# An attention loop of a graph network: block-2 scores and one VectorE step moved in their queues

## The chip, the cores and the metric

The kernel runs on one core of a Trainium2 chip. The metric is the device time of one execution in microseconds (us). Five engines with a queue each take part: TensorE (PE in the profile; PEld is its weight load), VectorE (DVE), ScalarE (ACT), GpSimd (POOL) and SyncE (SP), which issues most DMAs. Each works off its own instructions in the order in which they are written, and they wait for each other at semaphores.

## The reference, cut to what matters

A layer of graph attention on 384 nodes, then a mixture of eight experts. The part that the change touches is the attention of 16 heads of 64 columns:

```python
q2 = (q @ wiq.T + biq).reshape(N, H, D).transpose(1, 0, 2)
k2 = (k @ wik.T + bik).reshape(N, H, D).transpose(1, 0, 2)
v2 = (v @ wiv.T + biv).reshape(N, H, D).transpose(1, 0, 2)
scores = jnp.einsum('hnd,hmd->hnm', q2, k2) * scale + mask[None]
attn = jax.nn.softmax(scores, axis=-1)
out = jnp.einsum('hnm,hmd->hnd', attn, v2)
out = out.transpose(1, 0, 2).reshape(N, OUT_F)
return out @ wo.T + bo
```

With N = 384, H = 16, D = 64. Everything is in float32; for the large products each operand is split into a high and a low part (q_hi and q_lo, t_hi and t_lo, hi and lo of the weights) and three products are added.

## The kernel before, in words

The program has stages: normalisation of x; six projections (k, q, v, each twice); attention; the output projection with the router; then the experts, whose weights stream in. The order on every engine is written out by hand, as one function per engine, and nothing reorders it.

**Tiling of the attention.** Heads are taken in eight pairs (`PAIRS`), nodes in three blocks of 128 rows (`NT`), numbered i = 0, 1, 2. One loop on each engine runs p = 0 to 8; a pass of it is called round p here. In round p the kernel finishes pair p and prepares pairs p + 1 and p + 2.

**What happens to a block of scores**, in the order of the data:
- `scores(p, i)` (TensorE, matmuls at L1272) writes block i of both heads into one of two pairs of PSUM banks, chosen by the parity of n = 3p + i. So it waits (`score_max`) until the maxima of the block before the last, n - 2, were taken.
- `maxima(p, i)` (VectorE, L878) adds the mask, writes `pr` and takes the row maximum, one instruction a head (and a short one that reads the accumulator).
- `exps(p, i)` (ScalarE, L617) takes the exponentials of both heads and the row sums.
- `inverse(p, i)` (VectorE, L884) is the reciprocal of the sums.
- Normalisation of `pr`: blocks 0 and 1 on GpSimd (L497), block 2 on VectorE in `normalise_last(p)` (two instructions, L890).
- `turn(p, a)` (TensorE, L1289) transposes the nine 128x128 tiles of head a, three columns of three, into PSUM banks. The first column of `turn(p, 0)` waits for the normalisations. Each column waits until the bank that it overwrites was copied.
- The copies of the turned columns to `at`: four a round on ScalarE (`at_act_copy`, L646), two on VectorE (`at_dve_copy`, L922).
- `attend(p, j)` (TensorE, L1300) multiplies with the values and sums in one bank.
- The sum goes to `t_hi` on ScalarE (L660, which signals `o_hi_done`) and, behind it, what is left to `t_lo` on VectorE (L945, `o_lo_done`). The next pair's `attend` waits for `t_lo`, since there is only one bank for the sum.

**Order in round p, before.**
- TensorE: `turn(p, 0)`, `attend(p - 1, 0..2)`, `turn(p, 1)`, `scores(p + 2, 0..2)`.
- VectorE: `maxima(p + 1, 1)` with `inverse(p + 1, 0)` between its heads, copy, `maxima(p + 1, 2)`, `inverse(p + 1, 1)`, `inverse(p + 1, 2)`, `normalise_last(p + 1)`, `maxima(p + 2, 0)`, copy, `t_lo` of pair p - 1.
- ScalarE: copy, `exps(p + 1, 1)`, `exps(p + 1, 2)`, copy, copy, `t_hi` of pair p - 1, copy, `exps(p + 2, 0)`.
- GpSimd: the four normalisations of a pair, as their reciprocals come.

Weights come as 1 MiB chunks by SyncE (`raw<-in_wg`, `raw<-in_wf`); ScalarE writes hi (L581) and VectorE lo (L778). SyncE loads the residual rows and the rows of biases only when the scores of all pairs are done (`score_ready` at 48), and the first expert chunk behind them waits for the lo split of chunk 25 (`split_lo(OUT_LAST - 2)` in round 7). GpSimd adds a bias to the residual (L490) once that has landed.

Of the kernel before, what the change touches and what calls it, by code (L numbers as in the profile page):

```python
# [40 lines left out]
NT = N // P  # L41
# [4 lines left out]
PAIRS = HEADS // 2  # L46
# [60 lines left out]
def gnn_ffn(nc, x, src, dst, ety, srcb, dstb, ew, wg, bcols, bo, lng, lnb, lnbc_in, rw, egc, ebc, wf, b1, b2, be, out):  # L107
    ctx = ExitStack()
    with ctx:
# [658 lines left out]
        def _(dve):  # L768
# [7 lines left out]
            def split_lo(c):  # L776
                dve.wait_ge(hi_done, c + 1)
                dve.tensor_tensor(lo[SLOT[c]][:, :], raws[RAW[c]], f32(hi[SLOT[c]][:, :]), ALU.subtract).then_inc(lo_done, 1)  # L778
# [92 lines left out]
            def maxima(p, i, heads=(0, 1)):  # L871

                if p >= 3 and i == 0:
                    dve.wait_ge(p_turned, 6 * (p - 2))
                for a in heads:
                    n = NT * p + i
                    dve.wait_ge(score_ready, 2 * n + a + 1)
                    dve.tensor_tensor_reduce(out=pr[:, p % 3, a, i, :], in0=SCORES[n % 2][a][:, 0:N], in1=mask8[:, i, :],  # L878
                                             scale=-SCALE8, scalar=BIG, op0=ALU.add, op1=ALU.min,
                                             accum_out=negmax[:, p % 3, i, a:a + 1]).then_inc(score_max, 1)  # L880

            def inverse(p, i):
                dve.wait_ge(exp_done, 2 * (NT * p + i + 1))
                ins = dve.reciprocal(rinv[:, p % 3, i, :], rsum[:, p % 3, i, :])  # L884
                ins.then_inc(inverse_last if i == NT - 1 else inverse_ready, 1)

            def normalise_last(p):
                dve.wait_ge(inverse_last, p + 1)
                for a in range(2):
                    dve.tensor_scalar(pr[:, p % 3, a, NT - 1, :], pr[:, p % 3, a, NT - 1, :], rinv[:, p % 3, NT - 1, a:a + 1], None,  # L890
                                      ALU.mult).then_inc(normalised_last, 1)
# [25 lines left out]
            def at_dve_copy(m):  # L917
                dve.wait_ge(p_turned, m + 1)
                p, n = m // 6, m % 6
                if p and n >= 2:  # L920
                    dve.wait_ge(attended, NT * (p - 1) + (n - 2) % NT + 1)
                dve.tensor_copy(at[:, m % 8, :], TURNED[m % 3][:, 0:N]).then_inc(at_dve, 1)  # L922

            for p in range(PAIRS + 1):
                if p == 0:
                    inverse(1, 1)
                elif p + 1 < PAIRS:
                    maxima(p + 1, 1, (0,))
                    inverse(p + 1, 0)
                    maxima(p + 1, 1, (1,))  # L930
                if p < PAIRS:
                    at_dve_copy(6 * p + 1)
                if p + 1 < PAIRS:
                    maxima(p + 1, 2)
                    if p:
                        inverse(p + 1, 1)
                    inverse(p + 1, 2)
                    normalise_last(p + 1)
                if p + 2 < PAIRS:
                    maxima(p + 2, 0)  # L940
                if p < PAIRS:
                    at_dve_copy(6 * p + 4)
                if p >= 1:
                    dve.wait_ge(o_hi_done, p)
                    dve.scalar_tensor_tensor(out=t_lo[:, p - 1, :], in0=SUMMED[:, 0:N], scalar=gbias[:, 5, p - 1:p], in1=f32(t_hi[:, p - 1, :]),  # L945
                                             op0=ALU.add, op1=ALU.subtract).then_inc(o_lo_done, 1)
                if p == PAIRS - 1:
                    split_lo(OUT_LAST - 2)
            split_lo(OUT_LAST - 1)
            split_lo(OUT_LAST)  # L950
            split_lo(GNN_CHUNKS)
# [253 lines left out]
        def _(pe):  # L1205
# [58 lines left out]
            def scores(p, i):  # L1264

                n, tok = NT * p + i, slice(i * P, (i + 1) * P)
                if n >= 2:
                    pe.wait_ge(score_max, 2 * (n - 1))
                for step, (s, m) in enumerate(((0, 0), (0, 1), (1, 0))):
                    for a in range(2):  # L1270
                        rows = slice(HD * a, HD * (a + 1))
                        ins = pe.matmul(SCORES[n % 2][a][:, 0:N], (q_hi, q_lo)[s][rows, p, tok], (k_hi, k_lo)[m][rows, p, :],  # L1272
                                        start=step == 0, stop=step == 2)
                        if step == 2:
                            ins.then_inc(score_ready, 1)
# [59 lines left out]
            scores(1, 0)  # L1335
            half(11, (6, 7))
            scores(1, 1)
            scores(1, 2)
            for p in range(PAIRS + 1):
                if p < PAIRS:  # L1340
                    turn(p, 0)
                if p >= 1:
                    for j in range(NT):
                        attend(p - 1, j)
                if p < PAIRS:
                    turn(p, 1)
                if p + 2 < PAIRS:
                    for i in range(NT):
                        scores(p + 2, i)

            def router_turn(t, ks):
# [228 lines left out]
```

## Time and profile before

| | us |
|---|---|
| device time, median of 3 runs (518.59 to 519.07) | 518.99 |
| the profiled execution, its own time | 518.99 |
| its span in the profile | 517.2 |
| TensorE busy | 482.4 |
| VectorE busy | 382.4 |
| ScalarE busy | 274.1 |
| GpSimd busy | 171.6 |

The attention loop takes from 220.6 (first transposes) to 276.6 (first matmul of the output projection). The profile's views used below are: the table of stretches (busy time of each engine between two points of time, and the granted clock of TensorE, where 1.00 is full speed), and the timelines (start, duration, engine, line, operation, what is written from what, how many alike in a row, and in brackets how long the engine sat idle before it and who ended that). Times are from the start of the span. VectorE's and ScalarE's instructions overlap at their ends, so a step from start to start is shorter than a duration.

### The profile page before, as it was taken

Reading aid. Unit: us, or ns where it says so; the run is one execution under the profiler, and the core shown is the slowest. Engines: PE = TensorE matmul, PEld = TensorE weight load, DVE = VectorE, ACT = ScalarE, POOL = GpSimd, SP = SyncE. Lnnn points to the kernel's source line nnn. Section 1 sums busy time; section 2 is a strip of 40 time slices with the busy share of each in tenths; the row PEclk is TensorE's granted clock in tenths of the full one; section 3 lists DMA queues with packets and bytes.
Section 4 is the critical chain, followed back from the end, with each engine's and each line's share of the span. In section 5 each row is a group of like instructions: output and inputs, shape, how many; then the busy total and the mean of one; then the engine's idle time right before and its main releaser. Section 6 shows DMA issues by size and latency. Waiting matters only on the chain.

```text
span 517.2 us, 6811 instructions
## 1 busy us (share of the span) xinstructions
PE 482.4 (93%) x2599; PEld 414.2 (80%) x2599; DVE 382.4 (74%) x616; ACT 274.1 (53%) x382; POOL 171.6 (33%) x152
## 2 busy tenths in 40 slices
PE   8999999999999999978899999588999999999984
PEld 8999999999999987755656788467887787877772
DVE  4858989955353342478877987787898898898985
ACT  4725142423433243378785035249769669669531
POOL 5000543764645200456765532420201000000561
PEclk9999999999999999999999998579999999999988
DMA  8489655442424532200055733685788989987553
GB/s 294 161 307 376 167 196 220 164 163 86 148 93 164 169 122 81 81 1 2 1 168 217 284 123 122 207 308 209 303 324 362 398 330 403 352 302 323 182 182 124
DMA packets 21073, 106.33 MB, mean 206 GB/s; under 512 B 4864, under 2 KB 5248, under 8 KB 11312
## 3 DMA queue, kind: packets, MB, share of 16 engines
q1 hardware_dynamic: 15472, 91.53, 47.2%
q0 software_dynamic: 3696, 7.96, 4.8%
q10 hardware_dynamic: 1872, 6.39, 3.7%
q8 instruction: 21, 0.34, 0.3%
q14 instruction: 12, 0.10, 0.1%
HBM read 98.97 MB, written 6.91 MB: 205 GB/s over the span
## 4 chain that ended last, share of the span: by engine, by line
PE 58%; DVE 22%; ACT 10%; DMA 4%; issue 4%; POOL 0%; SPq 0%; DVEq 0%; ACTq 0%; POOLq 0%
PE ps L1209 45%; DVE lo L778 11%; ACT hi L581 4%; ACT xg L695 3%; PE ps L1289 3%; PE ps L1272 3%; PE ps L1300 2%; DMA raw<-in_wg 2%; PE ps L1317 2%; DVE eqt L861 1%; PE ps L1369 1%; DVE pr L878 1%; ACT pr L617 1%; DMA raw<-in_wf 1%; DMA xg<-z_rows,slot_tok 1%
## 5 line engine op out<-in xcount | busy, mean ns | idle before, releaser
L778 DVE TENSOR_TENSOR lo<-raw,hi 128x2048 fp32r<-128x2048 f32 x70 | 161.4, 2328 | 40.4 <-ACT hi L581 40.2
L581 ACT ACTIVATE hi<-raw 128x2048 fp32r<-128x2048 f32 x70 | 131.8, 1913 | 59.0 <-PE ps L1209 46.2
L466 POOL DMA_INDIRECT mask_rows<-colf,bits x48 | 63.1, 1315 | 90.9 <-DVE bits L869 43.6
L497 POOL TENSOR_SCALAR pr<-pr,small 128x384 f32<-128x384 f32 x32 | 40.4, 1275 | 57.8 <-DVE small L884 57.8
L1209 PE MATMUL ps<-xt_hi,lo 128*128 128x384 f32 x176 | 59.1, 336 | 0.0
L1209 PE MATMUL ps<-xt_hi,hi 128*128 128x384 f32 x176 | 59.1, 336 | 0.0
L1209 PE MATMUL ps<-xt_lo,hi 128*128 128x384 f32 x176 | 59.1, 336 | 0.0
L1209 PE MATMUL ps<-hi,xg_hi 128*128 128x512 f32 x128 | 52.0, 406 | 5.7 <-DVE lo L778 3.9
L1209 PE MATMUL ps<-lo,xg_hi 128*128 128x512 f32 x128 | 51.1, 400 | 0.0
L1209 PE MATMUL ps<-hi,xg_lo 128*128 128x512 f32 x128 | 51.1, 399 | 0.0
L1209 PE MATMUL ps<-t_hi,hi 128*128 128x384 f32 x128 | 43.1, 337 | 0.8 <-DVE t_lo L820 0.8
L1209 PE MATMUL ps<-t_hi,lo 128*128 128x384 f32 x128 | 43.0, 336 | 0.0
L1209 PE MATMUL ps<-t_lo,hi 128*128 128x384 f32 x128 | 43.0, 336 | 0.0
L1209 PE MATMUL ps<-hi,t_hi 128*128 128x512 f32 x96 | 39.8, 414 | 0.0
L1209 PE MATMUL ps<-hi,t_lo 128*128 128x512 f32 x96 | 37.9, 395 | 0.0
L1209 PE MATMUL ps<-lo,t_hi 128*128 128x512 f32 x96 | 37.9, 394 | 0.0
L617 ACT ACTIVATE pr<-pr,small 128x384 f32<-128x384 f32 x48 | 29.0, 607 | 14.4 <-DVE small L878 14.4
L1209 PEld LDWEIGHTS ps<-hi,xg_hi 128*128 128x128 f32 x128 | 24.6, 192 | 12.8 <-DVE lo L778 5.4
L525 POOL CAST selx<-sels 128x128 fp32r<-128x128 f32 x8 | 4.4, 551 | 87.3 <-PE ps L1209 86.5
L1209 PEld LDWEIGHTS ps<-xt_hi,lo 128*128 128x128 f32 x176 | 33.1, 188 | 0.0
L1209 PEld LDWEIGHTS ps<-xt_hi,hi 128*128 128x128 f32 x176 | 33.1, 188 | 0.0
L1209 PEld LDWEIGHTS ps<-xt_lo,hi 128*128 128x128 f32 x176 | 33.1, 188 | 0.0
(218 smaller groups left out, 966.8 us busy)
## 6 DMA issues: line engine op xcount, KB each, us to landing
raw<-in_wf SPq DMA_DIRECT2D x42, 1024.0 KB, 7.8
raw<-in_wg SPq DMA_DIRECT2D x28, 1024.0 KB, 4.9
xfb<-in_wf SPq DMA_DIRECT2D x6, 1024.0 KB, 7.2
src_i<-in_srcb ACTq DMA_DIRECT2D x4, 768.0 KB, 3.9
dst_i<-in_dstb ACTq DMA_DIRECT2D x4, 768.0 KB, 7.8
y_rows<-y SPq DMA_DIRECT2D x6, 512.0 KB, 3.0
xin<-in_x SPq DMA_DIRECT2D x3, 512.0 KB, 4.3
xres<-in_x SPq DMA_DIRECT2D x3, 512.0 KB, 4.2
```

Source lines behind the costliest of these rows:

```text
L466: pool.indirect_dma_start(out=mbuf[:, :], out_offset=bass.IndirectOffsetOnAxis(ap=bits[:, 1, g:g + 1], axis=0), in_=colf[:, 5, g:g + 1], i ...
L497: pool.tensor_scalar(pr[:, p % 3, a, i, :], pr[:, p % 3, a, i, :], rinv[:, p % 3, i, a:a + 1], None, ALU.mult).then_inc(normalised, 1)
L581: act.activation(hi[SLOT[c]][:, :], raws[RAW[c]], ACT.Copy).then_inc(hi_done, 1)
L617: act.activation(pr[:, p % 3, a, i, :], pr[:, p % 3, a, i, :], ACT.Exp, scale=-1.0, bias=negmax[:, p % 3, i, a:a + 1], accum_out=rsum[:, p ...
L695: ins = act.activation(xg[:, par, k * P:(k + 1) * P], B[5 + a][:, (k % 4) * P:(k % 4 + 1) * P], ACT.Identity, scale=egb[:, 0, e, k:k + 1], ...
L778: dve.tensor_tensor(lo[SLOT[c]][:, :], raws[RAW[c]], f32(hi[SLOT[c]][:, :]), ALU.subtract).then_inc(lo_done, 1)
L861: ins = dve.scalar_tensor_tensor(out=eqt[:, j % 2, 0:width], in0=keyb[:, j * P:j * P + width], scalar=colf[:, 2, g:g + 1], in1=later[:, 0: ...
L1209: ins = pe.matmul(o, a[s], b[m], start=first and n == 0, stop=last and n == 2)
L1272: ins = pe.matmul(SCORES[n % 2][a][:, 0:N], (q_hi, q_lo)[s][rows, p, tok], (k_hi, k_lo)[m][rows, p, :], start=step == 0, stop=step == 2)
L1289: ins = pe.transpose(TURNED[m % 3][:, i * P:(i + 1) * P], pr[:, p % 3, a, i, j * P:(j + 1) * P], ident[:, :])
L1300: ins = pe.matmul(SUMMED[HD * a:HD * (a + 1), 0:N], val[:, j, cut], at[:, m % 8, :], start=j == 0, stop=j == NT - 1)
L1317: ins = pe.matmul(banks(0)[b][:, 0:N], weight(0, k, slice(b * P, (b + 1) * P))[s], (xt_hi, xt_lo)[m][:, k, :], start=n == 0 and k == 0, st ...
```

## The change

Two blocks of code are put in another order; no instruction is added or removed.

```diff
@@ VectorE, the loop over p @@
                     maxima(p + 1, 2)
                     if p:
                         inverse(p + 1, 1)
-                    inverse(p + 1, 2)
-                    normalise_last(p + 1)
-                if p + 2 < PAIRS:
-                    maxima(p + 2, 0)
-                if p < PAIRS:
-                    at_dve_copy(6 * p + 4)
                 if p >= 1:
                     dve.wait_ge(o_hi_done, p)
                     dve.scalar_tensor_tensor(out=t_lo[:, p - 1, :], in0=SUMMED[:, 0:N], scalar=gbias[:, 5, p - 1:p], in1=f32(t_hi[:, p - 1, :]),
                                              op0=ALU.add, op1=ALU.subtract).then_inc(o_lo_done, 1)
+                if p + 1 < PAIRS:
+                    inverse(p + 1, 2)
+                    normalise_last(p + 1)
+                if p < PAIRS:
+                    at_dve_copy(6 * p + 4)
                 if p == PAIRS - 1:
                     split_lo(OUT_LAST - 2)
+                if p + 2 < PAIRS:
+                    maxima(p + 2, 0)
@@ TensorE @@
             scores(1, 1)
-            scores(1, 2)
             for p in range(PAIRS + 1):
                 if p < PAIRS:
                     turn(p, 0)
+                if p + 1 < PAIRS:
+                    scores(p + 1, 2)
                 if p >= 1:
                     for j in range(NT):
                         attend(p - 1, j)
                 if p < PAIRS:
                     turn(p, 1)
                 if p + 2 < PAIRS:
-                    for i in range(NT):
+                    for i in range(2):
                         scores(p + 2, i)
```

On TensorE the scores of block 2 go from the end of a round to behind the first transposes of the next. One round of the loop before, from `turn(p, 0)` (L1289) over `attend` (L1300) and `turn(p, 1)` to the scores of blocks 0, 1 and 2 (L1272):

```order
L1289 MATMUL ps<-ident,pr 128x128 x9
L1300 MATMUL ps<-at,val 64x384 x6
L1289 MATMUL ps<-ident,pr 128x128 x9
L1272 MATMUL ps<-k_hi,q_hi 128x384 x2
L1272 MATMUL ps<-k_lo,q_hi 128x384 x2
L1272 MATMUL ps<-k_hi,q_lo 128x384 x2
L1272 MATMUL ps<-k_hi,q_hi 128x384 x2
L1272 MATMUL ps<-k_lo,q_hi 128x384 x2
L1272 MATMUL ps<-k_hi,q_lo 128x384 x2
L1272 MATMUL ps<-k_hi,q_hi 128x384 x2
L1272 MATMUL ps<-k_lo,q_hi 128x384 x2
L1272 MATMUL ps<-k_hi,q_lo 128x384 x2
```

The same round in the changed kernel, where the lines stand one further down:

```order
L1290 MATMUL ps<-ident,pr 128x128 x9
L1273 MATMUL ps<-k_hi,q_hi 128x384 x2
L1273 MATMUL ps<-k_lo,q_hi 128x384 x2
L1273 MATMUL ps<-k_hi,q_lo 128x384 x2
L1301 MATMUL ps<-at,val 64x384 x6
L1290 MATMUL ps<-ident,pr 128x128 x9
L1273 MATMUL ps<-k_hi,q_hi 128x384 x2
L1273 MATMUL ps<-k_lo,q_hi 128x384 x2
L1273 MATMUL ps<-k_hi,q_lo 128x384 x2
L1273 MATMUL ps<-k_hi,q_hi 128x384 x2
L1273 MATMUL ps<-k_lo,q_hi 128x384 x2
L1273 MATMUL ps<-k_hi,q_lo 128x384 x2
```

The three rows of block 2 stand behind the first nine transposes, and belong to pair p + 1 instead of p + 2.

On VectorE, in the second half of a round before: the second head's maximum of block 2 (L878), the reciprocals of blocks 1 and 2 (L884), the normalisation of block 2 (L890), the maxima of block 0, the copy (L922) and t_lo (L945):

```order
L878 ISA pr,small<-ps,mask 128x384
L878 ISA small 128x1
L884 RECIPROCAL small<-small 128x2 x2
L890 TENSOR_SCALAR pr<-pr,small 128x384 x2
L878 ISA pr,small<-ps,mask 128x384
L878 ISA small 128x1
L878 ISA pr,small<-ps,mask 128x384
L878 ISA small 128x1
L922 COPY at<-ps 128x384
L945 SCALAR_TENSOR_TENSOR t_lo<-ps,gbias,t_hi 128x384
```

The same place in the changed kernel, where t_lo is at L939:

```order
L878 ISA pr,small<-ps,mask 128x384
L878 ISA small 128x1
L884 RECIPROCAL small<-small 128x2
L939 SCALAR_TENSOR_TENSOR t_lo<-ps,gbias,t_hi 128x384
L884 RECIPROCAL small<-small 128x2
L890 TENSOR_SCALAR pr<-pr,small 128x384 x2
L922 COPY at<-ps 128x384
L878 ISA pr,small<-ps,mask 128x384
L878 ISA small 128x1
L878 ISA pr,small<-ps,mask 128x384
L878 ISA small 128x1
```

t_lo moved from the end to between the two reciprocals, and the copy to ahead of the maxima of block 0. ScalarE's and GpSimd's instructions stand in the same order as before.

## Rows read from the trace of the kernel before

**Rows 1.** Table of stretches: two rounds' neighbourhoods, with its column line.

```profile
core 0: us, PE busy (x) PEld busy (x) DVE busy (x) ACT busy (x) POOL busy (x), PEclk, DMA share, GB/s
219.00:228.00 9.00, 6.07 (x50) 4.39 (x48) 6.19 (x20) 6.43 (x18) 3.85 (x3) 1.00 0.01 2
242.40:249.60 7.20, 6.49 (x51) 4.20 (x49) 5.93 (x21) 5.91 (x18) 5.02 (x4) 1.00 0.01 3
```

**Rows 2.** Timeline of TensorE in one round.

```profile
248.84 0.44 PE L1272 MATMUL ps<-k_hi,q_hi 64*128 64x384 f32 x2 [0.71 <-DVE small L878]
249.57 1.20 PE L1289 MATMUL ps<-ident,pr 128*128 128x128 f32 x9
253.98 0.44 PE L1272 MATMUL ps<-k_hi,q_hi 64*128 64x384 f32 x2
```

**Rows 3.** Timeline of VectorE in the same round.

```profile
244.02 0.55 DVE L878 CUSTOM_DVE_ANT_0 pr<-ps,mask 128x384 f32<-128x384 f32 x1
...
245.94 0.17 DVE L884 RECIPROCAL small<-small 128x2 f32<-128x2 f32 x1 [0.82 <-ACT pr L617]
246.14 1.18 DVE L890 TENSOR_SCALAR pr<-pr,small 128x384 f32<-128x384 f32 x2
247.74 0.56 DVE L878 CUSTOM_DVE_ANT_0 pr<-ps,mask 128x384 f32<-128x384 f32 x1 [0.42 <-PE ps L1272]
...
249.18 0.61 DVE L945 SCALAR_TENSOR_TENSOR t_lo<-ps,gbias,t_hi 128x384 fp32r<-128x384 f32 x1
249.70 0.55 DVE L878 CUSTOM_DVE_ANT_0 pr<-ps,mask 128x384 f32<-128x384 f32 x1
...
250.17 0.16 DVE L884 RECIPROCAL small<-small 128x2 f32<-128x2 f32 x1
...
250.71 0.55 DVE L922 COPY at<-ps 128x384 f32<-128x384 f32 x1
...
251.18 0.55 DVE L878 CUSTOM_DVE_ANT_0 pr<-ps,mask 128x384 f32<-128x384 f32 x1
```

**Rows 4.** Timeline of ScalarE in the same round.

```profile
245.81 0.88 ACT L646 ACTIVATE at<-ps 128x384 f32<-128x384 f32 x2
246.59 0.58 ACT L660 ACTIVATE t_hi<-ps,gbias 128x384 fp32r<-128x384 f32 x1
```

**Rows 5.** VectorE, the same steps at the loop's start and end.

```profile
226.28 0.56 DVE L878 CUSTOM_DVE_ANT_0 pr<-ps,mask 128x384 f32<-128x384 f32 x1 [0.51 <-PE ps L1272]
...
229.49 0.55 DVE L878 CUSTOM_DVE_ANT_0 pr<-ps,mask 128x384 f32<-128x384 f32 x1
...
265.53 0.55 DVE L878 CUSTOM_DVE_ANT_0 pr<-ps,mask 128x384 f32<-128x384 f32 x1
...
267.66 1.19 DVE L890 TENSOR_SCALAR pr<-pr,small 128x384 f32<-128x384 f32 x2
268.76 0.55 DVE L922 COPY at<-ps 128x384 f32<-128x384 f32 x1
```

**Rows 6.** t_hi on ScalarE, t_lo on VectorE where it waits.

```profile
273.23 0.57 ACT L660 ACTIVATE t_hi<-ps,gbias 128x384 fp32r<-128x384 f32 x1
...
273.83 0.62 DVE L945 SCALAR_TENSOR_TENSOR t_lo<-ps,gbias,t_hi 128x384 fp32r<-128x384 f32 x1
```

**Rows 7.** One normalisation each on GpSimd and VectorE, overlapping.

```profile
230.69 1.24 POOL L497 TENSOR_SCALAR pr<-pr,small 128x384 f32<-128x384 f32 x1 [0.96 <-DVE small L884]
...
231.79 0.42 DVE L890 TENSOR_SCALAR pr<-pr,small 128x384 f32<-128x384 f32 x1
```

**Rows 8.** The low split of a weight chunk on VectorE, at two places.

```profile
274.37 2.28 DVE L778 TENSOR_TENSOR lo<-raw,hi 128x2048 fp32r<-128x2048 f32 x1
...
283.50 4.40 DVE L778 TENSOR_TENSOR lo<-raw,hi 128x2048 fp32r<-128x2048 f32 x1 [0.23 <-ACT hi L581]
```

**Rows 9.** The last scores, and GpSimd's wait for the residual.

```profile
263.20 0.44 PE L1272 MATMUL ps<-k_hi,q_hi 64*128 64x384 f32 x2 [0.71 <-DVE small L878]
...
274.56 4.36 POOL L490 TENSOR_TENSOR xres<-xres,x2sg 128x1024 f32<-128x1024 f32 x1 [4.04 <-DMA raw<-in_lnb]
```

## The prediction

> **What bounds the kernel now.** I read the stretches first, then TensorE's order of time in one round of the attention loop, then VectorE's and ScalarE's in that round. In a round of 7.20 us TensorE is busy 6.49, VectorE 5.93, ScalarE 5.91 and GpSimd 5.02, all at a granted clock of 1.00 [rows 1]. No engine is full, so the round is set by a circle of waits. It runs through TensorE and one VectorE step: row maxima of block 0 at 247.74 [rows 3], block-2 scores at 248.84 after 0.71 idle, the transposes at 249.57, then attend and transposes without a gap up to the next block-0 scores at 253.98 [rows 2]. That is 1.10 + 0.73 + 4.41 = 6.24 us; the rest of the round's 7.16 (244.02 to 251.18 on VectorE [rows 3]), 0.92, is from those scores to the next maxima. Over five rounds the same VectorE step (first maximum of block 2) goes from 229.49 to 265.53 [rows 5], 7.21 us a round.
>
> The idle 0.71 is what the move of block 2's scores on TensorE would take away. Its cost is on VectorE. There t_lo (the rest of the attention output, written by o_lo) moves ahead of the last reciprocal and the last normalisation of the next pair. What it waits for, ScalarE's t_hi, stands behind the exponentials of block 2 and two copies in ScalarE's queue, and that queue is unchanged.
>
> **The change, step by step.** Call E the start of the first block-2 maximum in a round, and K that of the first block-0 maximum at its end.
>
> From E to t_hi: in the trace, E at 244.02 [rows 3] is followed by two exponentials, copies at 245.81 and t_hi at 246.59 [rows 4], back to back, so 2.57 us. Today this has cover, since t_lo is only reached at 249.18. From t_hi to t_lo where t_lo waits: 273.23 to 273.83 [rows 6], 0.60. So t_lo cannot start before E + 3.17. VectorE has nothing to do from about E + 1.0 (two maxima in steps of 0.47 and a short reciprocal), so it stands still for about 2.1 us. Today the reciprocal there starts at E + 1.92 (245.94) and waits 0.82 [rows 3]. Queued behind the waiting t_lo now are: the last reciprocal, both normalisations (TensorE's next transposes wait for them), the at copy, and the maxima of block 0 (ScalarE's next exponentials and TensorE's block-2 scores wait for them).
>
> From t_lo on: t_lo to the next VectorE instruction 0.52 (249.18 to 249.70); reciprocal to normalisation 0.20 (245.94 to 246.14) [rows 3]; the two normalisations 1.10 (267.66 to 268.76) [rows 5]; the at copy, now ahead of the maxima, 0.47 (250.71 to 251.18) [rows 3]. So K = E + 2.57 + 0.60 + 0.52 + 0.20 + 1.10 + 0.47 = E + 5.46.
>
> From K to the next E: the maxima of block 0 feed ScalarE, and VectorE's next reciprocal waits for both exponentials. Same pattern as E to its reciprocal, 1.92. Today a copy and t_lo stand between and cover it; now only the first block-1 maximum does (it would be ready at K + 1.43), so VectorE waits another 0.5. From that reciprocal to E 1.01 (250.17 to 251.18) [rows 3]. So K to E is 2.93, and the round is 5.46 + 2.93 = **8.39 us** against 7.21.
>
> Does anything else end later? TensorE's block-2 scores wait for K + 1.10, and give E by K + 1.10 + 0.92 = K + 2.02, before VectorE gets there. The third transpose of the second half needs the ScalarE copy at E + 1.79 and stalls somewhat, then block-0 scores follow: ready by about E + 3.7, ahead of E + 5.46. ScalarE is never later than the circle. GpSimd's three late normalisations end near E + 5, before the second half of the transposes at about E + 9.3. So TensorE gets more idle time (about 2 us a round), but off the path that sets the round.
>
> The sum, at the last comparable point, the at copy of round 6 (268.76 in the trace; TensorE's next transposes wait for it):
> - Opening. K of round 0 is at 226.28 [rows 5]. What is ahead of it (exponentials, copies, transposes with waits for ScalarE) keeps its order; block-2 scores of pair 1 wait behind the first transposes, but VectorE still has a reciprocal and a copy ahead of their maxima that wait for ScalarE, so that is covered. E of round 1 is then 226.28 + 2.93 = 229.21 instead of 229.49: **-0.28**. Without that cover it would cost at most the 0.9 of the transposes ahead of the scores.
> - Five rounds, E of round 1 to E of round 6: 5 x 8.39 = 41.95 instead of 36.04: **+5.91**.
> - Round 6, from E to the at copy: 4.99 (K's sum without the last 0.47) instead of 3.23 (265.53 to 268.76) [rows 5]: **+1.76**.
> - After it: t_lo of round 7 now goes ahead of an at copy. t_lo starts with its t_hi as today, at 273.83 [rows 6]; the copy follows at 274.35, in time for its matmuls, since the first of those wait for t_lo; the weight split behind it starts at 274.82 instead of 274.37, 0.45 later, and with it one 1 MiB load. I take **0**: that load's own split at 283.50 took 4.40 where the same form takes 2.28 at 274.37 [rows 8], so it stood some 2.1 us behind something (GpSimd adds to xres in that stretch), which swallows 0.45. Ends: -0.3 and +0.5. The loads of the residual wait for the last scores, issued at 263.20, and GpSimd waited for them until 274.56 [rows 9]. Those scores now come in round 6, at K + 1.10 = 271.16 - 2.93 + 1.10 = 269.33: 6.1 later, less than the 7.4 of the rest, so nothing is added.
>
> Sum: -0.28 + 5.91 + 1.76 + 0 = +7.39. The span goes from 517.2 to 524.6; the profiled execution took 518.99 us, 1.8 over its span and equal to the median of the three runs. So **526.4 us**.
>
> Least certain is the 1.10 for the two normalisations. They run beside GpSimd. One alone took 0.42 at 231.79, while a GpSimd instruction begun at 230.69 (1.24 long) was still going [rows 7]. Two free of it would take about 0.7 to 0.8: -0.35 a round, -2.1 in all. The five to six joints of the circle are each good to 0.03, another 1 us either way.
>
> The Trainium skill ("SBUF — State Buffer", section "SBUF: two separate sides") says that VectorE and GpSimd share one port pair as an exclusive lock that the winner keeps for its whole instruction. By that rule the first normalisation, issued about 0.2 us into GpSimd's last one, would stand still to its end; the trace disagrees for this pair, since 0.42 beside a running 1.24 leaves no room for a wait. What it would make of the time is a rival below.
>
> **The rivals.**
> - *The gap goes and nothing replaces it: faster.* The mechanism is the 0.71 idle on TensorE ahead of block-2 scores, which TensorE now spends on transposes. It decides if VectorE reaches K before TensorE's next block-2 scores need it, that is if t_lo's wait is off the path. TensorE's work would then set the round: 7.2 less the gap of 0.71 and some 0.1 of restart behind it, so 6.4. Six such gaps, the last at 263.20, give 518.99 - 6 x 0.8 = **514.2**. For it: TensorE is the busiest engine [rows 1], and the wait repeats every round. Against it: ScalarE's order, which puts t_hi at E + 2.57. Chance 0.07.
> - *VectorE's waits are shorter than I add up* (normalisations free of GpSimd, t_hi earlier because a copy moves). Rounds of 7.6 to 8.0, so +2 to +5: **521 to 524**. Chance 0.12; a tenth of that would end within 0.2%.
> - *GpSimd holds VectorE's normalisation to the end of its own instruction.* GpSimd starts its three about 0.25 behind the second reciprocal, at E + 1.2, so its last runs from about E + 3.7 to E + 5.0, and the first of VectorE's pair comes at E + 3.89. Held to E + 5.0 and then free, the pair would end near E + 5.65 instead of E + 4.99: 0.67 more in each of six rounds, +4: **530.4**. The 0.42 row speaks against it, the 4.40 in rows 8 for something like it between other forms. Chance 0.07.
> - *TensorE's clock falls,* since it idles some 2 us of 8.4. In 219 to 228, with 6.07 busy of 9.00, the clock was 1.00 [rows 1], its upper level of 2.4 GHz; the new round has about 6.5 of 8.4, a higher share. At the lower level, 1.2 GHz, its 6.5 us of work would take up to 13 and set the round: up to 5 x 5.8 = 29 us more, **over 530**. Chance 0.02.
> - *Forecast,* rounds of 8.2 to 8.5: 525 to 528. Chance 0.72.
>
> **How the numbers follow.** The likeliest case gives 526.4. The range 522.5 to 530.0 takes the forecast with its bounds, most of the shorter-wait case and a part of the GpSimd case. A measurement of this kernel tells about 0.2%, 1 us, from no change. Faster 0.07, within 0.2% 0.02, slower 0.91.
>
> **What the profile of the changed kernel should show.** Rounds of 8.4 us between equal VectorE steps. VectorE idle ahead of t_lo, released by ScalarE's t_hi, about 2.1 us in each of rounds 1 to 6, some 12.5 in all, and about 0.5 ahead of the first reciprocal of a round. TensorE's gap ahead of block-2 scores still there, about 0.8, now behind the first transposes; some 0.8 inside the second transposes, released by ScalarE's copy. First E near 229.2. Output projection starting near 284 instead of 276.6. Granted clock 1.00 through the loop. I am wrong if VectorE does not wait at t_lo, if that wait is there but rounds stay near 7.2, or if the loss is outside the loop.

## The result and the profile after

The changed kernel took 527.82 us (median of 4 runs, 525.79 to 530.61), the kernel before 519.03 beside it (518.59 to 519.08): a ratio of 1.0157, interval 1.0122 to 1.0193, so it is slower by 8.8 us. The profiled execution took 527.86 with a span of 526.1; before it was 518.99 and 517.2, so the two traces differ by what the medians do. The record has further executions of the changed kernel, 21 in all, from 523.75 to 530.61 with a median of 526.85; the comparison above rests on four of them.

The table of stretches, to be read against [rows 1]; first the column line, then the loop's start, one round, and two stretches at the end of the loop:

```profile
core 0: us, PE busy (x) PEld busy (x) DVE busy (x) ACT busy (x) POOL busy (x), PEclk, DMA share, GB/s
219.00:228.00 9.00, 6.91 (x55) 5.09 (x55) 6.46 (x21) 6.53 (x19) 3.85 (x3) 1.00 0.01 2
245.00:253.40 8.40, 6.86 (x50) 4.12 (x50) 5.90 (x21) 5.76 (x18) 4.92 (x4) 1.00 0.00 1
270.00:277.00 7.00, 4.28 (x28) 2.17 (x26) 4.50 (x14) 6.85 (x17) 4.92 (x4) 1.00 0.82 266
277.00:285.00 8.00, 6.95 (x37) 3.46 (x38) 2.60 (x4) 3.52 (x5) 2.36 (x1) 0.79 0.42 160
```

A round takes 8.4 us now, and VectorE and ScalarE are busy in it for what they were in 7.2. The work is the same and the waits are longer. The last row has something new, a granted clock under 1.00.

VectorE's timeline from one E to the next, which answers to [rows 3] and, for t_lo, to [rows 6]:

```profile
245.98 0.55 DVE L878 CUSTOM_DVE_ANT_0 pr<-ps,mask 128x384 f32<-128x384 f32 x1
...
246.93 0.16 DVE L884 RECIPROCAL small<-small 128x2 f32<-128x2 f32 x1
249.13 0.62 DVE L939 SCALAR_TENSOR_TENSOR t_lo<-ps,gbias,t_hi 128x384 fp32r<-128x384 f32 x1 [2.04 <-ACT t_hi L660]
249.66 0.15 DVE L884 RECIPROCAL small<-small 128x2 f32<-128x2 f32 x1
249.85 1.23 DVE L890 TENSOR_SCALAR pr<-pr,small 128x384 f32<-128x384 f32 x2
251.00 0.54 DVE L922 COPY at<-ps 128x384 f32<-128x384 f32 x1
251.46 0.54 DVE L878 CUSTOM_DVE_ANT_0 pr<-ps,mask 128x384 f32<-128x384 f32 x1
...
253.38 0.17 DVE L884 RECIPROCAL small<-small 128x2 f32<-128x2 f32 x1 [0.42 <-ACT pr L617]
...
254.40 0.55 DVE L878 CUSTOM_DVE_ANT_0 pr<-ps,mask 128x384 f32<-128x384 f32 x1
```

E is 245.98, K is 251.46, and the next E is 254.40: 5.48 and 2.94 us, 8.42 in all. ScalarE's timeline of the next round shows where t_lo's 2.04 comes from; it answers to [rows 4]:

```profile
256.20 0.85 ACT L646 ACTIVATE at<-ps 128x384 f32<-128x384 f32 x2
256.94 0.58 ACT L660 ACTIVATE t_hi<-ps,gbias 128x384 fp32r<-128x384 f32 x1
```

t_hi starts 2.54 us behind its E (254.40). The list of waits over the loop, whose columns are the total, the number of waits and the longest:

```profile
DVE t_lo L939 <- ACT t_hi L660: 17.2, 7, 5.0
ACT pr L617 <- DVE small L878: 14.7, 8, 2.6
```

Of the first row's 17.2 us, 5.0 is the last wait, in round 7; the six before it make 12.2. The second row is the answer to that: ScalarE now waits 2.57 us a round for block-0 maxima that stand behind t_lo. TensorE's timeline of the same round, for [rows 2]:

```profile
248.30 0.55 PE L1290 MATMUL ps<-ident,pr 128*128 128x128 f32 x3 [0.50 <-ACT at L646]
...
250.51 0.52 PE L1290 MATMUL ps<-ident,pr 128*128 128x128 f32 x3 [0.40 <-issue]
251.59 0.87 PE L1290 MATMUL ps<-ident,pr 128*128 128x128 f32 x6 [0.56 <-DVE at L922]
252.54 0.44 PE L1273 MATMUL ps<-k_hi,q_hi 64*128 64x384 f32 x2
...
253.27 2.16 PE L1301 MATMUL ps<-at,val 128*64 128x384 f32 x12
```

The gap of 0.71 ahead of block-2 scores is gone; those scores follow the transposes directly (252.54). In its place stand three smaller waits, all at the transposes: 0.50 inside the second ones (248.30), 0.40 ahead of the first ones of the next round (250.51) and 0.56 inside those (251.59). TensorE's timeline at the end of the loop:

```profile
275.78 0.52 PE L1290 MATMUL ps<-ident,pr 128*128 128x128 f32 x3 [1.66 <-DVE pr L890]
276.85 1.08 PE L1290 MATMUL ps<-ident,pr 128*128 128x128 f32 x6 [0.56 <-DVE at L922]
277.87 3.59 PE L1301 MATMUL ps<-at,val 128*64 128x384 f32 x12
...
283.64 2.16 PE L1301 MATMUL ps<-at,val 128*64 128x384 f32 x12 [1.05 <-DVE t_lo L939]
285.72 0.50 PE L1210 MATMUL ps<-hi,t_hi 128*128 128x512 f32 x1
```

The same twelve attend matmuls that take 2.16 us elsewhere take 3.59 here. One of the stretches of 2 us in them:

```profile
278.00:280.00 2.00, 2.00 (x8) 0.79 (x10) 0.00 (x0) 0.48 (x1) 0.00 (x0) 0.50 1.03 422
```

The clock, 0.50 of full speed, is at its lower level, 1.2 GHz, from 278 to 280. **Where the 8.9 us of span lie:** up to E of round 1, -0.36 (229.13 for 229.49); five rounds, +6.07 (to 271.24, so 8.42 each); round 6 up to its at copy, +1.79 (276.26, 5.02 behind its E, for 3.23); from there to the output projection, +1.63 (285.72 for 276.59, 9.13 later in all); after that, -0.26. The sum is +8.87.

### The profile page after: what moved, and what is told of

It reads as the page before. It is cut to its first block, busy times and chain, and to the rows that moved or that the text cites. A ratio compares the mean times of both kernels' runs of the same rounds, so it can differ in the third digit from the quotient of the medians.

```text
span 526.1 us, 6811 instructions
## 1 busy us (share of the span) xinstructions
PE 486.9 (93%) x2599; PEld 415.5 (79%) x2599; DVE 380.4 (72%) x616; ACT 273.7 (52%) x382; POOL 168.2 (32%) x152
## 4 chain that ended last, share of the span: by engine, by line
PE 53%; DVE 25%; ACT 14%; issue 4%; DMA 3%; SPq 0%; POOL 0%; DVEq 0%; ACTq 0%; POOLq 0%
PE ps L1210 44%; DVE lo L778 12%; ACT hi L581 4%; ACT pr L617 3%; ACT xg L695 3%; PE ps L1216 2%; DVE pr L878 2%; DMA raw<-in_wg 2%; PE ps L1318 2%; DVE eqt L861 1%; DVE at L922 1%; PE ps L1371 1%; PE ps L1301 1%; ACT xg_hi L699 1%; ACT at L646 1%
## 5 line engine op out<-in xcount | busy, mean ns | idle before, releaser
L778 DVE TENSOR_TENSOR lo<-raw,hi 128x2048 fp32r<-128x2048 f32 x70 | 159.3, 2299 | 42.2 <-ACT hi L581 42.0
L1290 PE MATMUL ps<-ident,pr 128*128 128x128 f32 x144 | 22.1, 284 | 11.7 <-ACT at L646 4.5
```

What stands on the lines that cost most here:

```text
L1290: ins = pe.transpose(TURNED[m % 3][:, i * P:(i + 1) * P], pr[:, p % 3, a, i, j * P:(j + 1) * P], ident[:, :])
```

## The experiments

The theory: the loss is VectorE's new place for t_lo, which waits for a t_hi that ScalarE reaches late. The first rival: TensorE's new order costs something by itself. The second, after the result: a part of the loss is TensorE's clock, in round 7 only. Names as in the prediction: E and K are VectorE's first maxima of block 2 and block 0.

**One half of the change at a time.** First TensorE's new order alone, with VectorE's loop as it was:

```diff
@@ VectorE, the loop over p, against the changed kernel @@
+                    inverse(p + 1, 2)
+                    normalise_last(p + 1)
+                if p + 2 < PAIRS:
+                    maxima(p + 2, 0)
+                if p < PAIRS:
+                    at_dve_copy(6 * p + 4)
                 if p >= 1:
                     dve.wait_ge(o_hi_done, p)
...
-                if p + 1 < PAIRS:
-                    inverse(p + 1, 2)
-                    normalise_last(p + 1)
-                if p < PAIRS:
-                    at_dve_copy(6 * p + 4)
                 if p == PAIRS - 1:
                     split_lo(OUT_LAST - 2)
-                if p + 2 < PAIRS:
-                    maxima(p + 2, 0)
```

> The change's TensorE order alone; VectorE's order is that of before. My theory: the gap of 0.71 us ahead of block-2 scores goes, but the third transpose column of the second half then waits for ScalarE's copy, which stands behind the exponentials of block 2. Round = 1.79 (first block-2 maximum to that copy) + 0.6 (copy to column) + 0.4 + 0.92 (scores to maxima) + 3.44 (block-0 maximum to block-2 maximum in the order of before, 247.74 to 251.18) = 7.15 us, so no change against 7.21: 518 to 519.5 us. Rival (TensorE's gap is what bounds the loop): rounds of 6.4 us, 514 us. Rival (TensorE's part causes the loss): 525 us or more.

Measured: 519.34 us, ratio 1.0006 (0.9983 to 1.0030); rounds of 7.26 to 7.31. TensorE's timeline of one round:

```profile
249.80 0.88 PE L1289 MATMUL ps<-ident,pr 128*128 128x128 f32 x6 [0.70 <-DVE at L922]
250.60 0.45 PE L1272 MATMUL ps<-k_hi,q_hi 64*128 64x384 f32 x2
```

The 0.71 ahead of block-2 scores is gone, and a 0.70 stands inside the first transposes, since VectorE's at copy is still behind the block-0 maxima. The time is as expected, the place of the new wait is not: I had put it at the third column of the second transposes, behind a ScalarE copy, and it is the second column of the first transposes, behind a VectorE copy. TensorE's order alone is worth nothing here: the wait has only moved, and VectorE's queue ends it in both kernels.

Then VectorE's new order alone, with TensorE's as it was before:

```diff
@@ TensorE, against the changed kernel @@
             scores(1, 1)
+            scores(1, 2)
...
-                if p + 1 < PAIRS:
-                    scores(p + 1, 2)
...
-                    for i in range(2):
+                    for i in range(NT):
                         scores(p + 2, i)
```

> The change's VectorE order alone; TensorE's order is that of before. My theory: the loss is here, so at least rounds of 8.42 us, and more, since the first transposes now also stand behind block-2 scores: they start at K + 1.83 and ScalarE's first copy at K + 2.4, which puts its block-2 exponentials some 0.45 us later than E + 0.6. Rounds of 8.9 us, 529 to 532 us. Rival (the two parts cause the loss together, neither alone): rounds near 7.2 us, 519 us.

Measured: 534.94 us, ratio 1.0314 (1.0286 to 1.0341), and rounds of 9.89 where I expected 8.9. Side and cause were right and the size was off by 1 us a round. A row of its stretches, and TensorE's timeline:

```profile
249.50:259.40 9.90, 7.82 (x49) 5.08 (x48) 5.60 (x22) 6.06 (x18) 4.92 (x4) 0.84 0.01 2
```

```profile
247.45 2.18 PE L1290 MATMUL ps<-ident,pr 128*128 128x128 f32 x9
...
256.49 0.45 PE L1273 MATMUL ps<-k_hi,q_hi 64*128 64x384 f32 x2 [2.08 <-DVE small L878]
```

Nine transposes take 2.18 us here and 1.20 in [rows 2]. TensorE stands still for 2.08 us in this round (2.07 to 2.28 in the traces of the others), and then its clock is down: 0.84 or 0.85 on average, in every round. The nine transposes behind the standstill run at the lower level. So the new places of the two queues belong together: put on top of it, TensorE's order saves some 7 of the 15.6 us that VectorE's costs (15.6 less the change's 8.8).

**t_lo's wait by itself.** The changed kernel, with t_lo behind the at copy:

```diff
@@ VectorE, the loop over p, against the changed kernel @@
-                if p >= 1:
-                    dve.wait_ge(o_hi_done, p)
-                    dve.scalar_tensor_tensor(out=t_lo[:, p - 1, :], in0=SUMMED[:, 0:N], scalar=gbias[:, 5, p - 1:p], in1=f32(t_hi[:, p - 1, :]),
-                                             op0=ALU.add, op1=ALU.subtract).then_inc(o_lo_done, 1)
                 if p + 1 < PAIRS:
                     inverse(p + 1, 2)
                     normalise_last(p + 1)
                 if p < PAIRS:
                     at_dve_copy(6 * p + 4)
+                if p >= 1:
+                    dve.wait_ge(o_hi_done, p)
+                    dve.scalar_tensor_tensor(out=t_lo[:, p - 1, :], in0=SUMMED[:, 0:N], scalar=gbias[:, 5, p - 1:p], in1=f32(t_hi[:, p - 1, :]),
+                                             op0=ALU.add, op1=ALU.subtract).then_inc(o_lo_done, 1)
```

> The changed kernel with t_lo taken from between the reciprocals to behind the normalisations and the at copy, still ahead of the block-0 maxima. My theory: t_hi is ready at E + 2.57, t_lo may start at E + 3.17 and VectorE reaches it at E + 1.92 + 0.20 + 1.15 + 0.47 = E + 3.74, so it waits for nothing; K = E + 4.26, K to E 2.90, rounds of 7.16 us and 518 to 520 us: the whole loss gone by this one place. Rival (the copy ahead of the block-0 maxima or the lost cover behind K is what costs): rounds above 7.6 us, 522 us or more.

Measured: 519.14 us, ratio 0.9998 (0.9972 to 1.0025); rounds of 7.16, as expected. VectorE's timeline of one round shows t_lo without a wait:

```profile
245.58 0.17 DVE L884 RECIPROCAL small<-small 128x2 f32<-128x2 f32 x1 [0.82 <-ACT pr L617]
...
247.35 0.60 DVE L944 SCALAR_TENSOR_TENSOR t_lo<-ps,gbias,t_hi 128x384 fp32r<-128x384 f32 x1
247.88 0.54 DVE L878 CUSTOM_DVE_ANT_0 pr<-ps,mask 128x384 f32<-128x384 f32 x1
...
249.80 0.17 DVE L884 RECIPROCAL small<-small 128x2 f32<-128x2 f32 x1 [0.42 <-ACT pr L617]
```

Moving one instruction by four places on its queue takes the whole loss away. This is the run that settles the cause. It also shows that no more than the loss is gained: VectorE still waits twice a round for ScalarE's exponentials, 0.82 and 0.42 us, and ScalarE 1.3 for VectorE's block-0 maxima. With t_lo's wait gone the round is 7.16, and not TensorE's 6.4.

The same wait from its other end, with t_lo where the change put it, and ScalarE's t_hi ahead of its two copies:

```diff
@@ ScalarE, the loop over p, against the changed kernel @@
+                if p >= 1:
+                    act.wait_ge(attended, NT * p)
+                    act.activation(t_hi[:, p - 1, :], SUMMED[:, 0:N], ACT.Identity, bias=gbias[:, 5, p - 1:p]).then_inc(o_hi_done, 1)
                 if p < PAIRS:
                     at_act_copy(6 * p + 2)
                     at_act_copy(6 * p + 3)
-                if p >= 1:
-                    act.wait_ge(attended, NT * p)
-                    act.activation(t_hi[:, p - 1, :], SUMMED[:, 0:N], ACT.Identity, bias=gbias[:, 5, p - 1:p]).then_inc(o_hi_done, 1)
```

> The changed kernel with nothing changed on VectorE or TensorE; on ScalarE t_hi goes ahead of the two copies that stood before it, so it is ready 0.78 us earlier after the first block-2 maximum. My theory: VectorE's wait at t_lo falls from 2.04 to about 1.26 us and the round by as much, from 8.42 to 7.64 us: 5 to 6 rounds, 4.3 us less than the changed kernel, 521 to 524 us. Rival (the wait at t_lo is not what sets the round): rounds stay at 8.4 us, 526 to 528 us.

Measured: 523.71 us, ratio 1.0083 (1.0053 to 1.0112), in the range; rounds of 7.86 where 7.64 was expected. VectorE's timeline:

```profile
247.73 0.62 DVE L939 SCALAR_TENSOR_TENSOR t_lo<-ps,gbias,t_hi 128x384 fp32r<-128x384 f32 x1 [1.29 <-ACT t_hi L657]
...
248.45 1.42 DVE L890 TENSOR_SCALAR pr<-pr,small 128x384 f32<-128x384 f32 x2
249.79 0.54 DVE L922 COPY at<-ps 128x384 f32<-128x384 f32 x1
```

t_lo's wait fell by 0.75, as the two copies are long, and the round by only 0.56. The rest is in the pair of normalisations: 1.34 us to the copy where the changed kernel has 1.15. They now lie wholly beside GpSimd's three (246.54 to 250.33 in this trace); in the changed kernel GpSimd is done at 250.86, before VectorE's second one ends at 251.08.

The loop's end is not free of the clock here either. A row of its stretches:

```profile
274.00:276.00 2.00, 2.00 (x10) 1.27 (x12) 0.56 (x1) 0.96 (x2) 0.00 (x0) 0.54 0.99 293
```

Ahead of it TensorE stood still three times, for 0.96, 0.64 and 0.55 us. The twelve attend matmuls behind that took 3.27 us.

**The clock in round 7.** Matmuls that do nothing (the identity with itself) in TensorE's idle time behind `turn(6, 1)`:

```diff
                 if p < PAIRS:
                     turn(p, 1)
+                if p == PAIRS - 2:
+                    pe.wait_ge(score_max, 2 * (NT * PAIRS - 1))
+                    keep_busy(14, B[0])
```

> The changed kernel with 14 matmuls of 128x128 on the identity put into TensorE's idle time of round 6, behind the second transposes (274.1 to 275.8 in the changed kernel's trace); they write a bank whose scores were used up. Theory (the part of the loss that I had not forecast comes from the clock, which was at half from 277.4 to 280.8 behind that idle time): granted clock 1.00 all through the loop, the twelve attend matmuls of round 7 take 2.16 instead of 3.59 us, the output projection starts at 283.6 to 284.0 instead of 285.7, and 1.5 to 2 us less than the changed kernel in the same rounds. Rival (the fall has nothing to do with what TensorE did there): still at half near 277, same time as the changed kernel or later by the matmuls.

Measured: 525.40 us, ratio 1.0119 (1.0090 to 1.0149). TensorE's timeline:

```profile
274.15 3.29 PE L1216 MATMUL ps<-ident 128*128 128x128 f32 x28
...
278.35 2.16 PE L1301 MATMUL ps<-at,val 128*64 128x384 f32 x12
```

Attend takes 2.16 again. But each added matmul is two records of about 0.11 us, so the fourteen ran 3.29 us, into the time in which the transposes could have started, and gave back part of the gain: the output projection starts at 284.77, later than the 283.6 to 284.0 that I expected, though ahead of the changed kernel's 285.72. So the same with seven, and with it the changed kernel once more, unchanged, on the same chip:

> The changed kernel itself once more, so that the kernels of this call can be compared with it in the same rounds. 1.012 to 1.019 times the kernel before; clock at half near 277 in the profile if the fall is a fixed consequence of TensorE's idle time there.

Measured: 529.31 us, ratio 1.0182 (1.0160 to 1.0203). Two rows of its stretches:

```profile
219.00:228.00 9.00, 6.91 (x46) 4.95 (x45) 5.96 (x20) 5.74 (x15) 3.89 (x4) 0.87 0.01 2
...
277.00:285.00 8.00, 7.58 (x30) 3.85 (x30) 1.79 (x4) 2.58 (x5) 2.91 (x2) 0.58 0.59 201
```

This is as expected, in time and clock. The clock is lower in the stretch of round 7, for longer than in the first profile of this kernel (0.58 for 0.79), and its attend there took 4.10 us. It is also lower at the loop's start, where the first profile had 1.00. TensorE stands still at that place for 1.53 us in both, ahead of the transposes at 224.88 there and at 225.16 here, with the same instructions up to it. So such a standstill does not lower the clock in every execution.

The kernel with seven:

```diff
-                    keep_busy(14, B[0])
+                    keep_busy(7, B[0])
```

> The changed kernel with 7 filler matmuls in TensorE's idle time of round 6 instead of 14; the 14 took 3.1 us and so ran over the 1.66 us of idle time. Theory (clock): 7 take 1.55 us and fit, the clock stays at 1.00 through the loop, the output projection starts at 283.8 to 284.2 instead of 285.7, and 1.5 to 2 us less than the changed kernel. Rival (14 were needed, 7 leave the activity too low): clock at half near 277 as in the changed kernel, and its time.

Measured: 524.62 us, ratio 1.0098 (1.0080 to 1.0116), 4.7 us less than the changed kernel beside it, more than expected. TensorE's timeline:

```profile
274.29 1.73 PE L1216 MATMUL ps<-ident 128*128 128x128 f32 x14
...
278.00 2.16 PE L1301 MATMUL ps<-at,val 128*64 128x384 f32 x12
...
284.43 0.50 PE L1210 MATMUL ps<-hi,t_hi 128*128 128x512 f32 x1
```

No stretch of 2 us from 270 to 284 is under 1.00. From E of round 6 (271.58) to the projection it is 12.85 us; it was 14.48 in the changed kernel's first profile and 15.45 in the second (272.68 to 288.13). So the clock costs 1.63 us there, or 2.60 where it stays down longer. The other 2.2 of the two profiles' 4.8 us are not in that stretch. 1.1 is ahead of E of round 6, and 0.92 of it is there already at E of round 1 (230.40 against 229.48), behind the low clock at the loop's start. Some 1.1 is behind the projection. There every profile has the same code, and the time from it to the span's end went from 237.3 to 241.3 us over all thirteen. I have no cause for that spread. So what the filler does at its place is 1.6 to 2.6 us, where I had expected 1.5 to 2, and the rest of the 4.7 is not shown to be its doing.

The same test on VectorE's order alone, where the clock was down in every round: eight such matmuls a round in the place of the 2.08 idle, on the kernel of the second experiment:

```diff
                     for i in range(NT):
+                        if i == NT - 1 and p >= 1:
+                            pe.wait_ge(o_lo_done, p)
+                            keep_busy(8, B[3])
                         scores(p + 2, i)
```

> The change's VectorE order alone (TensorE in the order of before) with 8 filler matmuls in each round's 2.1 us of TensorE idle time ahead of block-2 scores; they write the bank of the sum after t_lo was taken. Without them rounds took 9.89 us with a mean clock of 0.84, where I had forecast 8.9. Theory (the 1.0 us between is the clock alone): clock 1.00 in the loop, rounds of 8.9 to 9.0 us, 5 to 6 us less than the kernel without them, 1.019 to 1.023 times the kernel before. Rival (my circle for this order was wrong by 1 us): rounds of 9.8 us or more at a clock of 1.00, 1.03 times.

Measured: 529.79 us, ratio 1.0185 (1.0158 to 1.0212) where it was 1.0314 without them, so 5.2 us less with 40 matmuls more. A row of its stretches, and TensorE's timeline:

```profile
249.50:259.40 9.90, 9.59 (x74) 6.49 (x74) 6.96 (x26) 7.06 (x22) 5.26 (x5) 1.00 0.00 1
```

```profile
245.10 2.05 PE L1216 MATMUL ps<-ident 128*128 128x128 f32 x16
...
248.18 1.20 PE L1290 MATMUL ps<-ident,pr 128*128 128x128 f32 x9
```

Clock 1.00, transposes 1.20 again, steady rounds of 8.70 in place of 9.89. The clock costs this order 1.2 us a round, which covers the 1.0 by which the second experiment went beyond its expectation. Without the clock's part the round is 0.2 shorter than the 8.9 that I gave it, here too. The time saved would be larger but for the loop's start, which has no filler: there the clock was lower in this profile (0.57 from 224 to 229.8, for 1.00 without the filler), and E of round 1 came at 231.87, 2.06 later.

**A version that beats both.** TensorE's order as changed, and the two other queues sorted to it. In the names of steps below, m, i, l and x are a maximum, the reciprocals of a block, a last normalisation and an exponential (digits: block, head; for l the head alone), c is an at copy with its number, O is t_lo, H is t_hi and SPLIT the high part of a weight chunk:

```diff
@@ VectorE, ScalarE, the loops over p @@
+                for step in ("m10", "m11", "i0", "c1", "m20", "i1", "m21", "c4", "i2", "l0", "m00", "m01", "O", "l1"):
...
+                for step in ("c0", "x10", "x11", "c2", "x20", "x21", "c3", "H", "c5", "SPLIT", "x00", "x01"):
```

> TensorE's order is the changed one. VectorE: both block-1 maxima, then the reciprocal of block 0, copy, block-2 maxima around the reciprocal of block 1, second copy, last reciprocal, first normalisation, block-0 maxima, t_lo, second normalisation. ScalarE: the copy that the second half's third column needs goes ahead of the block-2 exponentials. My theory: each wait seen so far is answered by one move (t_lo behind what t_hi needs, the copy ahead of the reciprocal, ScalarE's copy ahead of the exponentials), so TensorE's own work of 6.4 us sets the round: 512.5 to 515.5 us. Rival (one of the waits comes back elsewhere): rounds of 7.0 us or more, 518 us or more.

Measured: **512.69 us**, ratio 0.9862 (0.9823 to 0.9901): 7.3 us faster than before, and 15 under the change's median. One round, and two rows of the list of waits over 235 to 262:

```profile
240.00:246.40 6.40, 6.40 (x52) 4.17 (x48) 5.63 (x23) 5.91 (x18) 4.90 (x4) 1.00 0.00 1
```

```profile
DVE at L922 <- PE ps L1287: 3.7, 5, 0.8
ACT pr L616 <- DVE small L877: 1.6, 5, 0.4
```

TensorE is busy 6.40 of 6.40, and the others wait for it. Rounds are 6.3 to 6.4, which is what the prediction's first rival said of a loop whose TensorE never waits (6.4, 514.2 us). It is what the change's own TensorE order can give once all three queues fit; t_lo out of the way by itself gave 7.16.

With both normalisations ahead of the maxima and t_lo last, the rest as there:

```diff
-                for step in ("m10", "m11", "i0", "c1", "m20", "i1", "m21", "c4", "i2", "l0", "m00", "m01", "O", "l1"):
+                for step in ("m10", "m11", "i0", "c1", "m20", "m21", "i1", "c4", "i2", "l0", "l1", "m00", "m01", "O"):
```

> As the kernel of three orders, but VectorE keeps its pairs whole (block-2 maxima, the two normalisations, block-0 maxima) and t_lo stands last. Theory: block-0 maxima come about 0.4 us later behind the last exponentials, rounds of 6.6 to 6.8 us, 514 to 517 us. Rival (only the place of the waits matters, not such half steps): the same as the kernel of three orders.

Measured: 515.36 us, ratio 0.9910 (0.9877 to 0.9943), rounds of 6.76 to 6.79. In its waits TensorE stands again for a maximum:

```profile
PE ps L1269 <- DVE small L877: 1.4, 4, 0.4
```

So one normalisation, one reciprocal (i1) and t_lo in other places are together worth 0.4 us a round; they were not taken apart. At last, attend and block-0 scores put between the columns of the transposes (T: head, column; A: block; s: scores of a block, s2o those of block 2 at their old place):

```diff
@@ TensorE, VectorE, ScalarE, the loops over p @@
+                for step in ("T00", "A0", "T01", "A1", "s0", "A2", "T02", "T10", "T11", "s1", "s2o", "T12"):
...
+                for step in ("i0", "m10", "m11", "m20", "m21", "c1", "m00", "i1", "m01", "i2", "l0", "O", "c4", "l1"):
...
+                for step in ("c0", "x10", "x11", "x20", "x21", "H", "c2", "c3", "x00", "x01", "c5", "SPLIT"):
```

> TensorE's attend matmuls and scores are put between the transposes column by column, scores of a pair all in the round before (as in the kernel before), ScalarE's t_hi ahead of two copies, VectorE's second copy behind t_lo. Theory: rounds of 6.2 us, since no transpose column waits for the copy of the bank that it overwrites, 511 to 514 us; TensorE pays a little for each change between kinds of matmul, so above the sum of its work. Rival (these changes cost TensorE more than the waits): rounds above 6.6 us, 515 us or more.

Measured: 513.60 us, ratio 0.9884 (0.9849 to 0.9919). I expected 6.2 a round and it had 6.77:

```profile
240.00:246.80 6.80, 6.80 (x50) 3.98 (x48) 5.53 (x21) 5.81 (x18) 5.05 (x5) 1.00 0.00 1
```

```profile
DVE pr L877 <- PE ps L1269: 3.9, 4, 1.0
ACT t_hi L663 <- PE ps L1298: 2.7, 4, 0.7
```

TensorE counts as busy all the time here too, yet for 6.8 us, with VectorE and ScalarE waiting for it: the expectation's rival, by the round. Its timeline shows where the 0.45 us over the kernel of three orders are, from start to start. Attend in three pieces takes 0.80 each (242.10 to 242.90 is one), 2.40 in all; in one piece there it takes 2.08 (245.80 to 247.88). The eighteen transposes in three pieces take 1.13, 0.80 and 0.48, so 2.41; in two pieces of 1.13 there, 2.26. The scores take 1.96 and 1.98. So the three further changes between kinds of matmul come with some 0.15 us each; why stays open. The whole kernel is only 0.9 slower. One reason is that TensorE has no wait at its loop's end, where the kernel of three orders has 0.90 and 1.05.

## Why the prediction was right, and where it was not

- **The circle through t_lo** was right, and the runs show it, by taking only t_lo away from its place (519.14, rounds of 7.16) and by shortening only its wait (523.71). Forecast and measured: t_hi at E + 2.57 and 2.54; the wait 2.1 and 2.04, six of them 12.5 and 12.2; K at E + 5.46 and 5.48; K to E 2.93 and 2.94; round 8.39 and 8.42.
- **The opening** was -0.28 and came to -0.36. **Round 6** was +1.76 and came to +1.79. At the last comparable point the sum was +7.39, and +7.50 was measured.
- **"After it: 0"** is the step that failed. There the changed kernel lost 1.63 us more. The weight split, which the step weighed, did come late, 1.00 behind its t_lo (282.96 to 283.96) for 0.54 before, and no loss is seen behind it (-0.26), though that part of the kernel varies by more than such a step. What the step left out is TensorE's clock, which the prediction gave 0.02 and denied with "granted clock 1.00 through the loop". Its argument was the busy share of a round, 6.5 of 8.4, and for the rounds that held (6.86 of 8.40 at 1.00). But it looked only at full rounds. Round 6 has no block-0 and block-1 scores of a further pair; behind its transposes TensorE had nothing, and was busy 4.28 of the 7.00 from 270 to 277, ahead of the fall; the kernel before was busy 6.50 of 7.00 at the same place of its loop (264.3 to 271.3) and kept 1.00. The two fillers bear the cause out: with them attend takes 2.16. And the row that the prediction leaned on, 219 to 228 at 1.00, is no safe ground: in the second profile of the changed kernel the same stretch had 0.87. The price in that rival, up to 29 us, was for the case that all rounds run at the lower level; the one that came was of one round. With it the sum would have been 528.0 for the 527.86 of the profiled execution (the later part, -0.26, takes most of the rest back). That the total came this close has some luck in it, as the part behind the projection alone varies by 4 us between profiles.
- **The two normalisations**, the least certain term: 1.10 forecast, 1.15 here (249.85 to 251.00), five hundredths a round. The 0.7 to 0.8 for a pair free of GpSimd was not met in this kernel, but in VectorE's order alone: there GpSimd's three ended at 254.39, VectorE's pair began at 254.26, and it took 0.75.
- **GpSimd's hold** on VectorE (530.4) did not come. GpSimd's last normalisation started at 249.62 and took 1.24; VectorE's first started at 249.85, inside it, and took 0.56. The Trainium skill ("SBUF — State Buffer", section "SBUF: two separate sides") says that the first of the two keeps the shared port pair for its whole instruction and the other blocks. By that rule VectorE's first would have waited to about 250.9; this trace disagrees, and has it done at 250.41, before GpSimd's own. It is not free of GpSimd either, as the next section shows.
- **TensorE's waits** were forecast as 0.8 ahead of block-2 scores and 0.8 in the second transposes. Ahead of the scores there is none. There are 0.40 ahead of the first transposes and 0.56 inside them, for VectorE's at copy of the round before, and 0.50 in the second. I had not followed that copy, which now stands behind t_lo, into TensorE's next transposes. None of it is on the circle: the steps of the circle alone add up to the round.
- **The first rival** (514.2) named a condition that is not enough. With t_lo's wait off the path and nothing else moved, the kernel takes 519.14, since VectorE and ScalarE still wait for each other. Its rounds of 6.4, set by TensorE's work, came only with VectorE's and ScalarE's queues sorted anew (512.69).

## What to carry to other kernels

An instruction that waits for another engine takes with it all that is queued behind it, so its place is right only behind the time at which its input is there; work that out from the other engine's queue before moving it. Orders of several in-order queues have to be sorted together: TensorE's alone was worth 0, VectorE's alone cost 15.6 us, and the three fitted to each other gained 7.3. Ask of TensorE's clock not only for the loop's steady round, but also for its first and last ones, where there is less work around the same wait.

## What the runs showed of the hardware

**The clock fell behind idle times of one to two us, but not each time.** In VectorE's order alone a standstill of 2.08 us in a round of 9.89, with 7.82 of 9.90 busy, went with a clock of 0.84, and every round was at 0.84 or 0.85; filled with matmuls that do nothing it was 1.00, and the round 1.2 us shorter. At the end of the loop 1.66 us, with 0.50 ahead of it, were followed by the lower level in both profiles of the changed kernel, and so were 0.96, 0.64 and 0.55 us with t_hi early. In the changed kernel's rounds the idle time is 1.5 us in sum, in pieces of 0.4 to 0.6, and the clock stayed at 1.00. At the loop's start 0.51 and 1.53 us stand in both profiles of the changed kernel: one kept 1.00, the other was at 0.50 from 226 to 228. Extra work for TensorE made both kernels faster.

**A change between kinds of matmul cost some 0.15 us.** This is an estimate from the steps of two orders of the same matmuls: 6.77 us a round with attend in three pieces and the transposes in three, 6.32 with one and two, so 0.45 for three further changes. That it is the change as such that costs was not tested apart.

**GpSimd slows a normalisation on VectorE by where the two meet.** The same instruction (128x384, from SBUF to SBUF) beside GpSimd's own took 0.42 us in [rows 7], 0.53 and 0.73 in the round of [rows 3], 0.56 and 0.74 in the changed kernel, and 0.76 and 0.73 with t_hi early; where GpSimd was all but done, in VectorE's order alone, both took 0.42. The pair, to the start of the copy, takes 0.67 there. Beside GpSimd it goes from 1.10 to 1.34 us, and GpSimd's three, 3.68 in the changed kernel, took 3.79 beside the slowest pair. What exactly makes one meeting dearer than another stays open.
